# A recurrent kernel whose GpSimd work beside the recurrence is moved and reordered

**Profile.** One profiled execution on the slowest core, in us unless ns is written; L12 is line 12 of the kernel. 1 busy time (PEld: TensorE's weight loads), 2 busy tenths in 40 slices (PEclk: granted clock), 3 DMA queues, 4 the chain that ended last, 5 costly groups with the idle time before them and its releaser, 6 DMA issues.

```text
span 1040.1 us, 44402 instructions
## 1 busy us (share of the span) xinstructions
PE 851.7 (82%) x17176; PEld 684.0 (66%) x17176; DVE 759.4 (73%) x3025; ACT 518.2 (50%) x1596; POOL 383.7 (37%) x538
## 2 busy tenths in 40 slices
PE   4667777537899999957799999999999999987194
PEld 2346564524566666634788889999999999965053
DVE  4447986697767766667888888888888888875043
ACT  0445666604666666634344445555555555542082
POOL 0315664475677777721523221111111111100553
PEclk9767998557999999987799999999999999997587
DMA  7700004221122322234200000000000000000213
GB/s 240 282 20 1 1 1 139 78 66 36 44 76 77 91 86 76 51 120 148 65 2 0 0 0 0 0 0 0 0 0 0 0 0 0 0 3 0 82 58 106
DMA packets 28689, 50.64 MB, mean 49 GB/s; under 512 B 5009, under 2 KB 18217, under 8 KB 28626
## 3 DMA queue, kind: packets, MB, share of 16 engines
q1 hardware_dynamic: 22130, 36.95, 10.9%
q0 software_dynamic: 6496, 12.84, 4.7%
HBM read 38.40 MB, written 11.38 MB: 48 GB/s over the span
## 4 chain that ended last, share of the span: by engine, by line
PE 27%; DVE 14%; issue 6%; ACT 3%; DMA 2%; POOL 2%; DVEq 0%; SPq 0%; POOLq 0%; ACTq 0%
PE quad L1479 11%; PE bank L1479 10%; DVE post L1642 3%; DVE post L1681 2%; ACT post L1595 2%; DVE post L1656 2%; DVE post L1650 1%; POOL x_scratch L1767 1%; DVE post L1687 1%; DMA post<-y_scratch 1%; DVE post L1682 1%; DVE post L1670 1%; PE bank L1822 1%; PE quad L1779 1%; PE quad L1494 1%
## 5 line engine op out<-in xcount | busy, mean ns | idle before, releaser
L1479 PE MATMUL quad<-post,area 128*128 128x32 f16 (+1 forms) x7520 | 238.3, 182 | 5.8 <-DVE post L1687 4.4
L1479 PEld LDWEIGHTS quad<-post,area 128*128 128x128 f16 x7520 | 218.1, 97 | 19.4 <-DVE post L1687 12.1
L1479 PE MATMUL bank<-post,area 128*128 128x32 f16 (+1 forms) x6260 | 193.8, 180 | 18.3 <-DVE post L1687 12.6
L1479 PEld LDWEIGHTS bank<-post,area 128*128 128x128 f16 x6260 | 176.6, 96 | 30.8 <-DVE post L1687 16.8
L1409 POOL COPY post<-post 128x32 f32 (+1 forms) x126 | 32.1, 255 | 346.8 <-DVE post L1687 343.7
L1581 ACT ACTIVATE post<-post 128x96 f32<-128x96 f32 x252 | 71.3, 283 | 142.1 <-DVE post L1642 142.1
L1642 DVE TENSOR_REDUCE post<-quad 128x96 f32<-128x192 f32 x378 | 99.3, 263 | 4.9 <-PE quad L1479 4.3
L1642 DVE TENSOR_REDUCE post<-bank 128x96 f32<-128x192 f32 x378 | 99.7, 264 | 3.4 <-PE bank L1479 2.7
L1670 DVE SCALAR_TENSOR_TENSOR post<-post 128x32 f32<-128x32 f32 x252 | 61.8, 245 | 44.8 <-ACT post L1595 36.2
L881 POOL DMA_INDIRECT y_scratch<-area x78 | 76.9, 986 | 43.0 <-DVE area L1268 23.8
L1595 ACT ACTIVATE post<-post 128x32 f32<-128x32 f32 x252 | 57.8, 229 | 65.4 <-DVE post L1656 65.4
(11 more groups left out here) (321 smaller groups left out, 1747.1 us busy)
## 6 DMA issues: line engine op xcount, KB each, us to landing
w0s<-in_w SPq DMA_DIRECT2D x12, 768.0 KB
area<-in_rec SPq DMA_DIRECT2D x7, 640.0 KB
post<-y_scratch SPq DMA_DIRECT2D x8, 504.0 KB
area<-in_w SPq DMA_DIRECT2D x4, 768.0 KB
area<-in_f SPq DMA_DIRECT2D x2, 1024.0 KB, 7.4
x_scratch<-post SPq DMA_DIRECT2D x1, 1564.0 KB, 8.5
area<-in_patches SPq DMA_DIRECT2D x1, 1488.4 KB
area<-in_taps SPq DMA_DIRECT2D x1, 1350.0 KB
```

What stands on the lines that cost most here:

```text
L1479: mm = pe.matmul(at[0][:, at[1] + out.start:at[1] + out.stop], rec_w[:, w, s, m * P:(m + 1) * P], operand, start=False, stop=False, skip_g ...
```

**Old kernel.**

| | before |
|---|---|
| time, median of 3 runs | 1043.47 us (1043.02 to 1044.79) |
| the profiled execution | 1041.95 us, span 1040.1 us |
| PE, TensorE matmul, busy | 851.7 us (82%) |
| DVE, VectorE, busy | 759.4 us (73%) |
| ACT, ScalarE, busy | 518.2 us (50%) |
| POOL, GpSimd, busy | 383.7 us (37%) |

**Reference program.**

```python
h = _L0_tok_ref(x, ...)                       # patches to tokens
h = jnp.concatenate([h, txt], axis=1)         # 16 x 126 tokens of width 128
h = h + _L0_attn_ref(_layernorm(h), ...)
h = h + _L0_ffn_ref(_layernorm(h), ...)       # 16 experts in groups
h = h + _L1_attn_ref(_layernorm(h), ...)      # the recurrence
h = h + _L1_ffn_ref(_layernorm(h), ...)       # 8 experts, one for each token
...
def step(carry, gx_t):                        # one of 126 steps, twice (two layers)
    h, c, m = carry
    g = gx_t + h @ Wh                         # 256 x 1280
    i, f, o = (jax.nn.sigmoid(...) for three fifths of g)
    c_tilde, m_new = (jnp.tanh(...) for the other two)
    c_new = f * c + i * c_tilde
    h_new = o * jnp.tanh(c_new) + m_new
    return ((h_new, c_new, m_new), h_new)
...
def _L1_ffn_ref(x, W1, b1, W2, b2, Wg, bg):
    idx = jnp.argmax(xf @ Wg + bg, axis=-1)
    for e in range(8):
        y = jax.nn.relu(xf @ W1[e] + b1[e]) @ W2[e] + b2[e]
        out = jnp.where((idx == e)[:, None], y, out)
```

**Patch.** GpSimd no longer splits the whole input ahead of the recurrence's steps; it writes the high and the low part of two steps straight into `xcur`, so that ScalarE's and VectorE's share of that split goes as well and `xpair` is gone. The split of the experts' weights and of the second bias moves out of the recurrence: ScalarE makes the high halves and VectorE the low ones behind it, in the last stage. The scratch for the rows is cleared by two transfers from a smaller block, one of them a broadcast. In the last stage, eight of sixteen row transposes are put behind the prefix matmuls, VectorE keeps a tile's result before it makes the low half of another, and the results are read back with four rows of one partition next to each other, with the last addition's addressing to match. Semaphore counts follow.

```diff
-            sp.wait_ge(sg("numbers"), NUMBERS + 3)
-            sp.dma_start(xs_dram.rearrange("(u p) n -> p u n", p=P),
-                         xs).then_inc(sg("xs_clear"), 16)
+            sp.wait_ge(sg("numbers"), NUMBERS + 2)
+            rows = xs_dram.rearrange("(u p) n -> p u n", p=P)
+            sp.dma_start(rows[:, :, 0:ID], blank.rearrange("p (u n) -> p u n", u=1).broadcast_to([P, PADS, ID])
+                         ).then_inc(sg("xs_clear"), 16)
+            sp.dma_start(rows[:, :, ID:XR].bitcast(I32), pad_ids).then_inc(sg("xs_clear"), 16)
 
         def rec_pool(pool):
-            pool.wait_ge(sg("xpair"), 1)
-
-            def x_low(p):
-
-                pool.wait_ge(sg("xpair_high"), p + 1)
-                pool.tensor_tensor(xpair[:, XPARTS[p], 1, :], xn_steps[:, XPARTS[p]], xpair[:, XPARTS[p], 0, :],
-                                   ALU.subtract).then_inc(sg("xpair"), 1)
+            normed(pool, "ln3", 1)
 
             def load(t, q):
 
                 if here(t, 2 * PAIR, SEQ):
                     pool.wait_ge(sg("pre_y0"), t - 3)
-                if isinstance(t, int) and t == FIRST.stop:
-                    pool.wait_ge(sg("xpair"), 2)
+                if isinstance(t, int) and t in (FIRST.stop, FIRST.stop + PAIR):
+                    normed(pool, "ln3", 2 if t == FIRST.stop else NBLK + 1)
                 settle(pool)
-                pool.tensor_copy(xcur[:, q], xpair[:, bass.ds(t, PAIR)].rearrange("p t g b -> p (t g b)")
-                                 ).then_inc(sg("xcur"), PAIR)
+                rows = xn_steps[:, bass.ds(t, PAIR)]
+                pool.tensor_copy(xcur_parts[:, q, :, 0, :], rows).then_inc(sg("xcur_high"), PAIR)
+                pool.wait_ge(sg("xcur_high"), t + PAIR)
+                settle(pool)
+                pool.tensor_tensor(xcur_parts[:, q, :, 1, :], rows, xcur_parts[:, q, :, 0, :], ALU.subtract
+                                   ).then_inc(sg("xcur"), PAIR)
 
             load(0, 0)
 
             def both(t, u):
                 if u % PAIR == 0 and here(t, 0, SEQ - 4):
                     load(t + PAIR, 1 - u // PAIR)
-                if isinstance(t, int) and t + 1 < len(XPARTS):
-                    x_low(t + 1)
-                elif isinstance(t, int) and t + 1 == len(XPARTS):
-                    pool.wait_ge(sg("xpair"), len(XPARTS))
                 if here(t, BEHIND + 1, SEQ + BEHIND):
                     v = (u - 1) % 4
                     pool.wait_ge(sg("state1"), t - BEHIND)
@@ -1411,56 +1405,18 @@
                                      ).then_inc(sg("hist"), 1)
 
             def ids():
-                pool.memset(xs[:, :, 0:ID], 0.0).then_inc(sg("numbers"), 1)
-                pool.memset(xs[:, :, ID + 1:XR], 0.0).then_inc(sg("numbers"), 1)
-                pool.iota(xs[:, :, ID:ID + 1].bitcast(I32), [[P, NT1], [0, 1]], base=TOKENS, channel_multiplier=1
+                pool.memset(blank, 0.0).then_inc(sg("numbers"), 1)
+                pool.iota(pad_ids, [[P, PADS], [0, XR - ID]], base=TOKENS, channel_multiplier=1
                           ).then_inc(sg("numbers"), 1)
-                pool.memset(xrow[:, :, ID + 1:XR], 0.0).then_inc(sg("numbers"), 1)
-                pool.iota(xrow[:, :, ID:ID + 1].bitcast(I32), [[SEQ, TILES], [0, 1]], base=0, channel_multiplier=1
+                pool.iota(xrow[:, :, ID:XR].bitcast(I32), [[SEQ, TILES], [0, XR - ID]], base=0, channel_multiplier=1
                           ).then_inc(sg("numbers"), 1)
                 pool.memset(ones, 1.0).then_inc(sg("numbers"), 1)
-
-            def b2_halves():
-                pool.wait_ge(sg("fg_in"), 48)
-                pool.tensor_tensor(f_bias, cols[:, FB1:FB1 + E1 * C1], number(N_BIAS, 1).broadcast_to([P, E1 * C1]), ALU.mult
-                                   ).then_inc(sg("f_bias"), 1)
-                pool.tensor_tensor(b2_row, b2_row, number(N_B2, 1, 1).rearrange("p (z n) -> p z n", z=1).broadcast_to([1, E1, D]),
-                                   ALU.mult).then_inc(sg("f_bias"), 1)
-                pool.wait_ge(sg("f_bias"), 2)
-                pool.tensor_copy(b2[:, :, 0, :], b2_row).then_inc(sg("f_bias"), 1)
-                pool.wait_ge(sg("f_bias"), 3)
-                pool.tensor_tensor(b2[:, :, 1, :], b2_row, b2[:, :, 0, :], ALU.subtract).then_inc(sg("f_bias"), 1)
-
-            def f_scaled(e):
-                pool.wait_ge(sg("f_in"), 32)
-                raw = f_raw[:, bass.ds(e, 1), :].rearrange("p e n -> p (e n)")
-                pool.tensor_tensor(raw, raw, eps[:, 3:4].broadcast_to([P, F0]), ALU.mult).then_inc(sg("f_scaled"), 1)
-
-            def f_high(e):
-                raw = f_raw[:, bass.ds(e, 1), :].rearrange("p e n -> p (e n)")
-                pool.wait_ge(sg("f_scaled"), e + 1)
-                settle(pool)
-                pool.tensor_copy(fw[:, bass.ds(e * F_ROW, F0)], raw).then_inc(sg("f_high"), 1)
-
-            def f_low(e):
-                raw = f_raw[:, bass.ds(e, 1), :].rearrange("p e n -> p (e n)")
-                pool.wait_ge(sg("f_high"), e + 1)
-                settle(pool)
-                pool.tensor_tensor(fw[:, bass.ds(e * F_ROW + F0, F0)], raw, fw[:, bass.ds(e * F_ROW, F0)], ALU.subtract
-                                   ).then_inc(sg("f_low"), 1)
 
             for t in range(2 * BEHIND):
                 both(t, t % 4)
                 if t == 5:
                     ids()
-                if t == 6:
-                    b2_halves()
-            with pool.Fori(2, 2 + E1) as i:
-                for u in range(4):
-                    both(i * 4 + u, u)
-                    if u < 3:
-                        (f_scaled, f_high, f_low)[u](i - 2)
-            with pool.Fori(2 + E1, SEQ // 4) as i:
+            with pool.Fori(2, SEQ // 4) as i:
...
-            def x_high(p):
-
-                normed(act, "ln3", XREADY[p])
-                act.activation(xpair[:, XPARTS[p], 0, :], xn_steps[:, XPARTS[p]], ACT.Copy).then_inc(sg("xpair_high"), 1)
-
-            x_high(0)
...
-            dve.wait_ge(sg("xpair_high"), 1)
-            dve.tensor_tensor(xpair[:, XPARTS[0], 1, :], xn_steps[:, XPARTS[0]], xpair[:, XPARTS[0], 0, :], ALU.subtract
-                              ).then_inc(sg("xpair"), 1)
...
-                             y1_dram[j * BLK:(j + 1) * BLK, :].rearrange("(t p) d -> p t d", p=SEQ)
+                             y1_dram[j * BLK:(j + 1) * BLK, :].rearrange("(p t) d -> p t d", p=SEQ)
...
-            for t in range(TILES):
-                mm = pe.transpose(bank[ROWS1_BANK[t // QUARTER]][0:SEQ, t % QUARTER * D:(t % QUARTER + 1) * D],
-                                  xn[:, t * SEQ:(t + 1) * SEQ], ident)
-                if t % QUARTER == QUARTER - 1:
-                    mm.then_inc(sg("rows_ps"), 1)
-
+            def rows_of(j):
+                for t in range(j * QUARTER, (j + 1) * QUARTER):
+                    mm = pe.transpose(bank[ROWS1_BANK[j]][0:SEQ, t % QUARTER * D:(t % QUARTER + 1) * D],
+                                      xn[:, t * SEQ:(t + 1) * SEQ], ident)
+                mm.then_inc(sg("rows_ps"), 1)
+
+            rows_of(0)
+            rows_of(1)
             pe.wait_ge(sg("route_dve"), AFTER["taken1"])
             pe.matmul(PREFIX1[0:SEQ, 0:EW1 + E1], const16[0:SEQ, K_BEFORE:K_BEFORE + SEQ], taken1, start=True, stop=False,
                       skip_group_check=True)
@@ -1793,6 +1739,8 @@
                                taken1[:, t * E1:(t + 1) * E1].rearrange("p (z e) -> p z e", z=1).broadcast_to(
                                    [SEQ, TILES - t, E1]), start=False, stop=t == TILES - 1, skip_group_check=True)
             mm.then_inc(sg("route_pe"), 1)
+            rows_of(2)
+            rows_of(3)
...
+            act.wait_ge(sg("f_in"), 32)
+            for e in range(E1):
+                act.activation(fw[:, e * F_ROW:e * F_ROW + F0], f_raw[:, e, :], ACT.Copy, scale=W_SCALE
+                               ).then_inc(sg("f_high"), 1)
+            act.wait_ge(sg("fg_in"), 48)
+            act.activation(b2[:, :, 0, :], b2_row, ACT.Copy, scale=HID_SCALE * W_SCALE).then_inc(sg("f_high"), 1)
...
+            def f_low(e):
+                dve.wait_ge(sg("f_high"), e + 1)
+                high = fw[:, e * F_ROW:e * F_ROW + F0]
+                dve.scalar_tensor_tensor(out=fw[:, e * F_ROW + F0:(e + 1) * F_ROW], in0=f_raw[:, e, :], scalar=W_SCALE,
+                                         in1=high, op0=ALU.mult, op1=ALU.subtract).then_inc(sg("f_low"), 1)
+
             dve.memset(tiles1, 0.0)
             link(dve, dve.memset(taken1[:, EW1:EW1 + E1], 0.0))
+            dve.tensor_scalar(f_bias, cols[:, FB1:FB1 + E1 * C1], HID_SCALE, None, ALU.mult).then_inc(sg("f_bias"), 1)
+            for e in range(E1 // 2):
+                f_low(e)
...
+            for e in range(E1 // 2, E1):
+                f_low(e)
+            dve.wait_ge(sg("f_high"), E1 + 1)
+            dve.scalar_tensor_tensor(out=b2[:, :, 1, :], in0=b2_row, scalar=HID_SCALE * W_SCALE, in1=b2[:, :, 0, :],
```

(39 more changed lines are left out.)

**Estimate beforehand.** TensorE was taken as the bound in the undisturbed recurrence, busy 99.6 of 100 us. The terms 10.6 + 4 - 2 + 1.2 + 1 + 0.3 gave 15.1 us less, 1028.4 us, with 1021 to 1037 in 8 of 10 cases.

**Outcome.** Faster: a run takes 1.5% less time than it did.

| | before | after |
|---|---|---|
| time, median | 1043.48 us (10 runs, 1039.33 to 1045.36) | 1025.94 us (9 runs, 1024.67 to 1035.31) |
| ratio | 1 | 0.9853 (95%: 0.9826 to 0.988) |
| the profiled execution | 1041.95 us, span 1040.1 us | 1029.46 us, span 1027.6 us |

What follows compares the result with a forecast made beforehand.

Steps and rivals of the forecast that it cites:

- the first steps' term: Unrolled first steps: a clear of 2.6 us and a bias part of 5.0 us leave GpSimd; half counted, 4 us less.
- the charge for the second small operation: Recurrence: a second small GpSimd operation of about 0.24 us in each of 63 pairs of steps, charged 2 us more.
- the last stage: Behind the recurrence: earlier prefix matmuls 1.2 us, longer read-back pieces 1 us, VectorE's new tile order 0.3 us less.
- The term of 10.6 us for the weights: Steps 8 to 39: without GpSimd's 8 weight splits a step takes 3.29 us instead of 3.62, 10.6 us less.
- the rival of 1057 us: All 63 pairs: second GpSimd operation and wait, some 0.5 us, fall on the state chain, 31 us more; slower overall 0.04.
- "No cost" for the weights' work behind the recurrence: Behind the recurrence: ScalarE and VectorE split weights in waits (11.7 and 5.3 us idle) and during the scatter, no cost.
- The prefix: Last stage: prefix matmuls start at 956.58 us behind eight transposes, though the choice is there at 955.4; 1.2 us less.
- Reading the results back in 2 KB pieces: Last stage: longer read-back pieces cut 1 us of the 3.2 us before the first transpose of the results.
- VectorE's order in the tiles: Last stage: VectorE's new order of work in the tiles, 0.3 us less.

**Why the prediction was right.**

The prediction of 1028.4 us (1021 to 1037, 0.93 for faster) held: 1025.94 us measured, 15.3 us less by the ratio where the sum said 15.1. The mechanism that carries two thirds of it, GpSimd's long operations holding VectorE up beside steps 8 to 39, was right. That the sum came out within 0.2 us is luck: the first steps' term was right for half a reason, the charge for the second small operation was too high by 1 us, and the last stage, which was to give 2.5 us, gave something between nothing and 1.5.

**The main cause.** GpSimd split the eight experts' weights beside steps 8 to 39, and each of its 24 long operations, which read tensors, held up a VectorE product with two inputs in SBUF until it ended, 13 us in all; VectorE is in the chain from state to state, and TensorE, at full clock, was busy only 90% of the time. With the split gone the 32 steps take 107.0 us instead of 116.6. With the split alone put back into the changed kernel they take 117.3 us and the kernel 0.9934 of the time before instead of 0.9853. With memsets of the same length in its place they take 106.5 us and the kernel 1027.49 us. The product's mean in this stretch is 0.401 us before, 0.192 after, 0.379 with the split back and 0.193 beside the memsets. So in these steps it is what GpSimd reads that costs, not that it is busy or that its later copies wait.

**The term of 10.6 us for the weights**, from the matmul rates in two stretches (30.65 and 33.8 per us), was 9.7 us between the traces and 10.4 with the split put back. Reading a stretch's rate against an undisturbed one's was the step that carried the prediction.

**The term of 4 us for the first steps** came out as 4.1, but its reasoning was only half right. It charged half of the clear of the scratch and of the second bias's split, 7.6 us of GpSimd's time. Put back together in one run, a memset like the clear and operations like the bias's cost steps 4 to 7 1 to 2 us, and these steps had gained 1.7. The memset stretched no VectorE operation, but TensorE waited 0.98 us for the copy behind it; the others stretched three VectorE operations to 0.56, 0.93 and 2.03 us. The other 2.4 us, in steps 0 to 3, are left for the inputs' split, which the sum did not count: its long low halves of 1.1 us held VectorE up (a product of 1.00 us instead of 0.23) and delayed the copy that TensorE waited for (1.2 us). That split was not put back alone, and kernels alike in these stretches differ by up to 1.1 us.

**The charge of 2 us for the second small operation per pair of steps** was 1.1 us: steps 40 to 123 take 279.5 us instead of 278.8, the last ones 0.3 us more, and in other kernels with both small operations these 84 steps took 278.4 to 279.5 us, so that it can hardly be told from nothing. TensorE stays 99.6% busy there. So the rival of 1057 us, in which that operation falls on the chain from state to state, did not come.

**The last stage** was to give 2.5 us and gave 1.5 between the two traces. About 1.0 of that is not the change's: from the first logits to VectorE's choice it took 8.7 us before and 7.6 after, because TensorE's clock fell to 0.50 just ahead of the logits before (by 0.2 us) and 1.0 us into them after. The two kernels of the experiments with the same last stage took 105.5 and 106.8 us from the last state to the end, against 105.2 after and 106.7 before. By terms:

- **"No cost" for the weights' work behind the recurrence** was the step that failed. ScalarE's eight passes do fit its idle time. But four low halves and the bias's stood beside the start of the scatter, and VectorE with two inputs in SBUF held up GpSimd's second row, 2.83 us instead of 0.98; from the first row's start to the last row's it took 21.1 us instead of 19.4, a cost of 1.7 us that the sum put at nothing. With the four low halves moved ahead of the choice it took 19.8, and the choice came no later.
- **The prefix**, sized at 1.2 us, gave 0.27 from the choice to VectorE's first operation on the prefix. It no longer waits for transposes, but TensorE now pauses ahead of it (0.2 us, its weight load 0.6) and runs it at half its clock, 1.2 GHz, 1.81 us instead of 1.03. With the old order put back into the new kernel the same stretch took 3.13 us against 2.36.
- **Reading the results back in 2 KB pieces**, sized at 1 us, gave 0.2 us to the first transpose (2.94 against 3.18), and in the other kernels with it between nothing and 0.4. The last addition, whose output now steps by four elements, takes 1.05 us four times instead of 0.68.
- **VectorE's order in the tiles**, sized at 0.3 us, was sized too low if the tiles' gain is its own. From the last result to the last scatter (start to start) it takes 1.50 us instead of 1.80, and from the tiles' first transpose to the last result 38.9 us instead of 39.8 (38.8 to 39.4 in the other kernels with the new order): 1.2 us together, 0.7 to 1.3 over all of them. It was not run alone.

What stays open: the pace of the last stage in single traces moves by 1 us with TensorE's clock (the stretch from the first logits to the choice took 7.6 to 8.7 us in the seven kernels), so that terms under 1 us are read from their own rows and not from the time. That the first stretch of the program varies by up to 4 us between executions was seen and not explained.

**What to carry to other kernels.**

Work put on GpSimd "beside" a chain through VectorE was not free here where it read tensors for long and VectorE's links had two inputs in SBUF. The same time spent in memsets cost nothing in the loop, and a reduction with its one input in PSUM ran on. Look for VectorE operations that end together with GpSimd's, and compare the rate of the critical engine with that of an undisturbed stretch to price it. Even work that reads nothing delays what stands behind it on GpSimd: a memset of 2.27 us in the first steps made TensorE wait 0.98 us for the next inputs. The hold-up also goes the other way round: VectorE passes with two inputs in SBUF, moved behind the chain, should not stand beside GpSimd's scatter, but where VectorE waits for TensorE and GpSimd has nothing to do yet. A memset of the same length, put in place of a suspected operation, separates contention from lateness in one run.

**What the runs showed of the hardware.**

- One partition is enough: a GpSimd subtraction on 1 x 1024 elements (2.12 us) held a 128 x 32 product of VectorE for 2.03 us, ten times its 0.19. A VectorE reduction out of PSUM kept its 0.36 us beside a GpSimd operation of 1.88 us of that kind.
- A row scatter by an indirect transfer, issued by GpSimd, waits for VectorE operations whose two inputs are both in SBUF: in all six kernels with such operations there, the held row ended 0.86 us behind them, after 2.81 to 2.83 us in four kernels and 1.55 and 1.53 us in two, instead of 0.98. The Trainium skill, page "SBUF — State Buffer", section "Who interferes with whom", reports `tensor_tensor` as not stalling a transfer of GpSimd's queue, and names as inferred that making descriptors needs only the write side; for this scatter, which takes its rows' places from a tensor, beside `scalar_tensor_tensor`, the measurement differs, and the measurement decides. What of the row's work is held was not isolated.
- TensorE's granted clock fell from full (2.4 GHz) to 0.50 (1.2 GHz) in all seven kernels, between 3.0 us ahead of the logits' start and 1.0 us behind it. TensorE had been partly idle until then: in the two stretches of 2 us ahead it was busy for 0.10 and 1.16 us before, and for 0.59 and 1.18 us after. Where TensorE went from the logits through all transposes to the prefix it rose there (mean of a 2 us stretch 0.88 before, 0.83 with the old order in the new kernel); with the pause of 0.2 us after eight transposes it stayed at 0.50 through the prefix. That the pause is the reason was not isolated.
- A VectorE addition of 504 elements that reads and writes SBUF with a step of 16 bytes took 1.05 us, in order 0.68.
